# Routing tables from half a batch's counts, tile phases moved three tiles ahead, and GpSimd's sends in pairs

## The chip, the cores and the metric

The kernel runs on one core of a Trainium2 chip. A core has five engines with a queue of instructions each: TensorE (PE, matrix products; PEld is its weight load), VectorE (DVE), ScalarE (ACT), GpSimd (POOL) and SyncE (SP). An instruction starts when those ahead of it in its queue are issued and the semaphores it names have reached their values. The metric is the device time of one execution in microseconds (us), median over the runs. Times inside an execution count from the span's start.

## The reference

Input: 8 batches of 512 tokens with 128 features, float32. Part one is a small recurrent layer, part two a mixture of 8 experts with 2 experts per token, each with a layernorm ahead, a layernorm behind and a residual:

```
h      = relu(inp @ W_in.T + b_in)        # inp = mix*x + (1-mix)*x shifted by a token, x normalised
state  = state*decay + h_t                # a scan over the 512 tokens of a batch
x      = x + layernorm(states @ W_out.T + b_out)
logits = layernorm(x) @ gate_kernel       # top 2 of 8, softmax of the two
y      = (silu(xe @ w0[e]) * (xe @ w1[e])) @ wo[e]     # for both experts of each token
x      = x + layernorm(sum of the two weighted y)
```

Every (token, expert) pair has to be computed: 8192 pairs. The kernel sorts them by expert in DRAM and works on tiles of 128 rows of one expert, 71 tiles in all (64 full ones and up to 7 for the remainders).

## The kernel before

**Part one, the queues before the loop.** Batches 0 to 3 are begun there, in an order written out by hand on each engine: statistics (`start1`), normalise, transpose (`turn1`), mix, times W_in, relu, `scan`, times W_out, statistics (`start2`), `residual`, statistics (`start3`), `normalise3`, transpose (`turn2`), `times_gate`, `top`, `choose`, `ranks` (on PE: a row's place among the rows of its expert, by products of 0/1 matrices), `put` (on DVE: counts of rows by expert, and `place`, the DRAM row of each pair). Beside it ACT rounds w0 and w1 to their high parts (`round_w`) and POOL (w0) and DVE (`split_rest`, w1) subtract these for the low parts.

**Sends.** GpSimd's `send_row(b, n)` scatters 128 normalised rows (token group n // 2, choice n % 2) to their places by an indirect DMA; eight of them make a batch. `send_y(t)` scatters the 128 results of tile t to the pairs' rows. Both stand in POOL's one queue.

**The loop over slots.** Slot t of 76 turns the rows of tile t (`turn_tile`), runs the two first layers of tile t-1, the transpose of tile t-2 and the last layer of tile t-3 on PE, with ACT and DVE (`x_hi`, `x_lo`, silu, product, copies) between them; ACT's `take_y(t - 4)` copies a result out and POOL sends it. Slots come in rounds of 8 (k = t // 8, s = t % 8). In round k, `a_slot(k, s)` of each engine does one step of part one for batch k+4, of routing for batch k+3, sends the rows of batch k+2, and DVE works out the table of phase k+2.

**Phases.** The tiles are taken in 7 phases: 0 to 7, 8 to 15, ..., 40 to 47, 48 to 70. A phase's table (which expert and which DRAM rows each of its tiles has) takes only rows of batches that are counted. Phase p waits on SP for its table and for all rows of batches up to p to have landed (`s_sent`), then SP loads its tiles, up to 16 ahead. The last phase takes what is left, so it needs all eight batches, eight zero rows behind the experts' last rows (`pad_row`) and the spare tiles.

**The end.** From tile 62 on, POOL, DVE and ACT sum the pairs of finished batches, normalise and add them; the last batch's pairs are loaded when all results have landed (`wait_sent(TILES)`), and its sum, statistics, power (POOL), normalising and store end the program.

Of the functions below, `slots`, `send_row`, `send_y`, the `a_slot` of each engine and the loops at the end of each engine's block matter most.

## Time and profile before

| | |
|---|---|
| median of 3 runs (range) | 311.86 us (311.69 to 312.01) |
| profiled execution: device time, span | 311.58 us, 309.7 us |
| PE / DVE / ACT / POOL busy over the span | 81% / 67% / 59% / 57% |
| PE busy from 78 us to 286.4 us | 208.33 of 208.40 us |
| first `turn_tile`, last result sent | 61.97 us, 294.53 us |

The program has three stretches: before the first tile (about 62 us), the tiles (to 286.4 us), and the end (23.3 us). Averages over the span mix them, so each is read by itself.

### The profile page before, as it was taken

To read this page: it belongs to the slowest core of one execution; us is meant where nothing else is said; L and a number is where in the kernel's file an instruction comes from. 1 tells how busy PE (TensorE), PEld (TensorE's weight loads), DVE (VectorE), ACT (ScalarE), POOL (GpSimd) and SP (SyncE) were. 2 spreads that over 40 slices of the span, in tenths; PEclk is the share of its full clock that TensorE was granted. 3 is DMA by queue.
4 is the path that set the end of the run, shared out by engine and by line. 5 is a ranking of instruction groups with operands and counts; after the bars stand their busy time and mean duration, and the time that the engine had idled before them with its cause. 6 is when DMAs were issued, how large, how long until landed. Compare 5 with 4: busy or idle time off the path is not lost.

```text
span 309.7 us, 6818 instructions
## 1 busy us (share of the span) xinstructions
PE 250.9 (81%) x1615; PEld 214.0 (69%) x1615; DVE 206.4 (67%) x926; ACT 181.5 (59%) x439; POOL 175.7 (57%) x197
## 2 busy tenths in 40 slices
PE   0564445269999999999999999999999999999300
PEld 0241432257889888898889888888888888898300
DVE  3789799756587559549656946785653444889672
ACT  3575464416675865757674675566566666677501
POOL 7028377357227865874775687777333333558821
PEclk9995555577999999999999999999999999999855
DMA  5899511131121122113212211432332119020056
GB/s 161 178 384 304 148 56 52 37 79 44 41 66 45 44 71 69 46 54 88 62 44 79 62 45 61 106 115 80 95 80 59 51 39 409 29 79 15 0 152 187
DMA packets 27971, 29.56 MB, mean 95 GB/s; under 512 B 4538, under 2 KB 21148, under 8 KB 27936
## 3 DMA queue, kind: packets, MB, share of 16 engines
q1 hardware_dynamic: 22672, 20.04, 23.0%
q0 software_dynamic: 4544, 8.97, 8.9%
q8 instruction: 16, 0.26, 0.4%
q10 hardware_dynamic: 720, 0.13, 0.2%
q14 instruction: 19, 0.16, 0.2%
HBM read 17.53 MB, written 12.05 MB: 96 GB/s over the span
## 4 chain that ended last, share of the span: by engine, by line
PE 73%; DVE 9%; POOL 5%; DMA 5%; issue 3%; ACT 3%; POOLq 0%; SPq 0%; DVEq 0%; ACTq 0%
PE bank L1568 20%; PE bank L1517 11%; PE bank L1518 11%; PE bank L1519 11%; PE bank L1552 10%; POOL expert_rows L411 3%; PE bank L1512 3%; PE bank L1442 2%; PE bank L1469 2%; DMA sb_early<-pair_rows 1%; DMA sb_x<-in_L_attn_x 1%; DVE sb_early L811 1%; PE bank L1453 1%; PE bank L1434 1%; PE bank L1462 1%
## 5 line engine op out<-in xcount | busy, mean ns | idle before, releaser
L422 POOL DMA_INDIRECT pair_rows<-sb_y_rows,sb_y_pair x71 | 71.0, 1000 | 57.6 <-ACT sb_y_rows L607 38.4
L411 POOL DMA_INDIRECT expert_rows<-sb_row,sb_place x64 | 63.7, 995 | 30.7 <-issue 17.6
L1568 PE MATMUL bank<-sb_w_raw,sb_gatedT 128*128 x568 | 75.1, 275 | 0.2 <-ACT sb_gatedT L597 0.2
L1220 DVE TENSOR_TENSOR sb_w_raw<-bank,sb_w_raw 128x512 f32<-128x512 f32 x71 | 49.0, 690 | 34.1 <-PE bank L1519 23.8
L1568 PEld LDWEIGHTS bank<-sb_w_raw,sb_gatedT 128*128 128x128 f32 x568 | 69.0, 192 | 0.4 <-issue 0.4
L597 ACT ACTIVATE sb_gatedT<-bank 128x512 f32<-128x512 f32 x71 | 42.3, 596 | 35.0 <-PE bank L1552 34.8
L1517 PE MATMUL bank<-sb_w_parts,sb_x_hi 128*128 x142 | 62.8, 442 | 0.0
L1518 PE MATMUL bank<-sb_w_parts,sb_x_lo 128*128 x142 | 56.7, 399 | 0.0
L1519 PE MATMUL bank<-sb_w_parts,sb_x_hi 128*128 x142 | 56.7, 399 | 0.0
L592 ACT ACTIVATE sb_w_raw<-bank 128x512 f32<-128x512 f32 x71 | 42.5, 599 | 7.6 <-PE bank L1519 6.6
L1213 DVE TENSOR_TENSOR sb_x_lo<-bank,sb_x_hi 128x128 fp32r<-128x128 f32 x71 | 20.4, 287 | 36.4 <-ACT sb_x_hi L587 35.9
L1552 PE MATMUL bank<-sb_ident,sb_w_raw 128*128 128x128 f32 x284 | 42.8, 273 | 0.4 <-DVE sb_w_raw L1220 0.4
L587 ACT ACTIVATE sb_x_hi<-bank 128x128 fp32r<-128x128 f32 x71 | 19.6, 277 | 38.8 <-PE bank L1512 38.7
L1552 PEld LDWEIGHTS bank<-sb_ident,sb_w_raw 128*128 128x128 f32 x284 | 34.7, 141 | 9.4 <-issue 0.8
L1519 PEld LDWEIGHTS bank<-sb_w_parts,sb_x_hi 128*128 128x128 f32 x142 | 27.1, 191 | 6.4
L1517 PEld LDWEIGHTS bank<-sb_w_parts,sb_x_hi 128*128 128x128 f32 x142 | 27.6, 194 | 4.6 <-issue 1.2
L1518 PEld LDWEIGHTS bank<-sb_w_parts,sb_x_lo 128*128 128x128 f32 x142 | 27.4, 193 | 3.2
L607 ACT ACTIVATE sb_y_rows<-bank,sb_y_weight 128x128 f32<-128x128 f32 x71 | 25.6, 362 | 0.0
L1512 PE MATMUL bank<-sb_ident,sb_taken_rows 128*128 128x128 f32 x71 | 20.0, 282 | 4.1 <-DMA sb_taken_rows<-expert_rows 4.1
L1442 PE MATMUL bank<-sb_early,sb_w_inT 128*128 128x512 f32 x16 | 11.4, 804 | 9.1 <-DVE sb_early L803 9.1
L261 POOL TENSOR_TENSOR sb_w_parts<-sb_w_raw,sb_w_parts 128x512 fp32r<-128x512 f32 x8 | 9.9, 1265 | 15.3 <-ACT sb_w_parts L554 15.3
L541 ACT ACTIVATE sb_row<-sb_x,sb_nm,sb_rs 128x128 f32<-128x128 f32 x32 | 14.3, 487 | 7.4 <-DVE sb_nm L766 7.4
(177 smaller groups left out, 348.4 us busy)
## 6 DMA issues: line engine op xcount, KB each, us to landing
sb_taken_rows<-expert_rows SPq DMA_DIRECT2D x71, 65.5 KB, 1.9
sb_w_raw<-in_L_ffn_w SPq DMA_DIRECT2D x2, 2048.0 KB, 14.4
sb_w_raw<-pair_rows SPq DMA_DIRECT2D x3, 1024.0 KB, 7.2
out_dram<-sb_x SPq DMA_DIRECT2D x3, 512.0 KB, 6.2
pair_rows<-sb_y_rows,sb_y_pair POOLq DMA_INDIRECT x71, 2.3
sb_x<-in_L_attn_x SPq DMA_DIRECT2D x4, 256.0 KB, 5.8
expert_rows<-sb_row,sb_place POOLq DMA_INDIRECT x64, 2.4
sb_early<-pair_rows SPq DMA_DIRECT2D x2, 512.0 KB, 3.9
```

What stands on the lines that cost most here:

```text
L411: pool.indirect_dma_start(expert_rows[:, :], bass.IndirectOffsetOnAxis(ap=place[b % ROWS][:, k, j:j + 1], axis=0), row[b % ROWS][:, j, :], ...
L422: pool.indirect_dma_start(pair_rows[:, :], bass.IndirectOffsetOnAxis(ap=y_pair[group % 2][:, t % PAIRS:t % PAIRS + 1], axis=0), y_rows[slo ...
L592: act.activation(silu[t % 2][:], p_l1[:], ACT.Silu).then_inc(c["silu"], 1)
L597: act.activation(gatedT[t % 2][:], p_gatedT[:], ACT.Copy).then_inc(c["gatedT"], 1)
L607: act.activation(y_rows[t % Y_SLOTS][:], p_y[t % 2][:, 0:D], ACT.Copy, scale=y_weight[group % 2][:, t % PAIRS:t % PAIRS + 1]).then_inc(c[" ...
L1220: dve.tensor_tensor(gated[t % 2][:], p_l2[:], silu[t % 2][:], ALU.mult).then_inc(c["gated"], 1)
L1512: pe.transpose(p_xeT[:, 0:P], taken_rows[:, t % RING, 0:D], ident[:]).then_inc(c["xeT_ps"], 1)
L1517: pe.matmul(to, x_hi, w_hi, start=True, stop=False)
L1518: pe.matmul(to, x_lo, w_hi, start=False, stop=False)
L1519: return pe.matmul(to, x_hi, w_lo, start=False, stop=True)
L1552: last = pe.transpose(p_gatedT[:, n * P:(n + 1) * P], gated[t % 2][:, n * P:(n + 1) * P], ident[:])
L1568: last = pe.matmul(p_y[t % 2][:, 0:D], gatedT[t % 2][:, n * P:(n + 1) * P], wo.rearrange("p o d -> p (o d)"), start=(n == 0), stop=(n == F ...
```

## The change

**Tables from half a batch.** `ranks` forms, with three more products of 8 columns each, the counts after the first two token groups of a batch, and `put` hands these to the tables (only the last batch still gives its whole count). The table of phase p so takes rows of batches 0 to p-1 and of half of batch p. Each batch has two semaphores for its sends, one per half, and SP waits for only the first half of batch p, save in the last phase, where it waits for both halves of batches 5 to 7.

**Phases three tiles ahead.** They begin at tiles 0, 5, 13, 21, 29, 37 and 45. Rounds are counted by (t + 3) // 8; the first three slots do two steps of round 0 each (steps 0 and 1, 2 and 3, 4 and 5).

**POOL.** In odd slots below 48 it sends two results (of tiles t-5 and t-4) and then, where the slot's step is even, two row groups: a batch's rows go in steps 0, 2, 4 and 6 of its round instead of 0 to 3.

**Order before the loop.** On DVE the second batch's statistics move behind `choose`, `put(2)` and all of `split_rest` move ahead of `scan(3)`; `ranks(2)` moves ahead of the loop on PE; the wait for w1's low part moves from tile 0's first layer to its second.

**The end.** Five groups of powers instead of four; ACT normalises batches 0 to 6 and DVE adds 2 to 6, POOL 0 and 1.

```
--- before.py
+++ after.py
-FULL_TILES = STEP * (PHASES - 1)
+SHIFT = 3
+FULL_TILES = STEP * (PHASES - 1) - SHIFT
...
-FIRST_OLD_TILES = FULL_TILES + STEP
-OLD_TILES = FULL_TILES + STEP + E - 1
+FIRST_OLD_TILES = STEP * PHASES
+OLD_TILES = STEP * PHASES + E - 1
...
+        def first_tile(p):
+            return max(STEP * (p - 1) - SHIFT, 0)
...
-                yield t // STEP, t % STEP, t
+                yield (t + SHIFT) // STEP, (t + SHIFT) % STEP, t
+
+        def steps_of(k, s, t):
+
+            if t < SHIFT:
+                return ((0, 2 * t), (0, 2 * t + 1))
+            return ((k, s),)
+
+        def parts_of(k, s, t, part, of):
+
+            if t < SHIFT:
+                return [(0, 2 * t + part, n) for n in range(of)] if part < 2 else []
+            return [(k, s, part)]
...
                 for b in range(max(0, p - ROWS + 1), p + 1):
-                    sp.wait_ge(s_sent[b % ROWS], sent_by(b))
+                    sp.wait_ge(s_sent[b % ROWS][0], sent_by(b))
+                    if b < p or p == PHASES:
+                        sp.wait_ge(s_sent[b % ROWS][1], sent_by(b))
...
             def a_slot(k, s):
                 b1, b2, sent = k + 4, k + 3, k + 2
-                if s < G:
-                    send_row(sent, K * s)
-                    send_row(sent, K * s + 1)
+                if s % 2 == 0:
+                    send_row(sent, s)
+                    send_row(sent, s + 1)
...
             for k, s, t in slots():
-                a_slot(k, s)
-                send_y(t - 4)
+                if t >= FULL_TILES + 3:
+                    send_y(t - 4)
+                elif t % 2 == 1:
+                    send_y(t - 5)
+                    send_y(t - 4)
+                for step in steps_of(k, s, t):
+                    a_slot(*step)
...
+                if b < B - 1:
+                    for j in (0, 1, G):
+                        pe.matmul(p_rank[:, (G + 1) * E:(G + 2) * E], ones_b[:],
+                                  taken[n][:, j, :], start=(j == 0), stop=(j == G))
...
-            split_rest(4, 6)
-            scan(3)
-            split_rest(6, 8)
-            rest_offset()
+            rest_sums(10, 16)
+            rest_mean_var()
+            mix_rows(3)
+            split_rest(0, 2)
             top(2)
             choose(2)
+            split_rest(2, 4)
+            put(2)
+            split_rest(4, 8)
+            scan(3)
+            rest_offset()
...
-                elif t == FIRST_OLD_TILES + 16:
-                    normalise4(1, 3, 0, G)
+                elif t == FIRST_OLD_TILES + 17:
+                    normalise4(3, 6, 0, G)
```

On VectorE, the end of the queue before the loop, before the change: `sb_w_parts` is the split of w1, the line with `sb_decay_row` is `scan(3)`, `sb_rest_nm` the offsets that ACT waits for to normalise batch 4, `sb_x_lo0` the first step of tile 0.

```order
L261 TENSOR_TENSOR sb_w_parts<-sb_w_raw,sb_w_parts 128x4x128 [waits w_hi]
L261 TENSOR_TENSOR sb_w_parts<-sb_w_raw,sb_w_parts 128x4x128
L811 SCALAR_TENSOR_TENSOR sb_early<-sb_decay_row,sb_early 128x512 [waits a_hidden]
L261 TENSOR_TENSOR sb_w_parts<-sb_w_raw,sb_w_parts 128x4x128 [waits w_hi]
L261 TENSOR_TENSOR sb_w_parts<-sb_w_raw,sb_w_parts 128x4x128
L795 RECIPROCAL sb_rest_rs<-sb_rest_sd 128x16 [waits rest_sd]
L797 SCALAR_TENSOR_TENSOR sb_rest_nm<-sb_rest_mv,sb_rest_rs 128x16 [waits rest_rs]
L858 MAX sb_top8_0<-bank7 128x8 [waits a_gate_ps]
```

The same place after the change, with `put(2)` (`sb_place2`) in it:

```order
L943 TENSOR_REDUCE sb_place2<-sb_place4_0 128x8 [waits a_place4]
L264 TENSOR_TENSOR sb_w_parts<-sb_w_raw,sb_w_parts 128x4x128 [waits w_hi]
L264 TENSOR_TENSOR sb_w_parts<-sb_w_raw,sb_w_parts 128x4x128
L264 TENSOR_TENSOR sb_w_parts<-sb_w_raw,sb_w_parts 128x4x128 [waits w_hi]
L264 TENSOR_TENSOR sb_w_parts<-sb_w_raw,sb_w_parts 128x4x128
L838 SCALAR_TENSOR_TENSOR sb_early<-sb_decay_row,sb_early 128x512 [waits a_hidden]
L822 RECIPROCAL sb_rest_rs<-sb_rest_sd 128x16 [waits rest_sd]
L824 SCALAR_TENSOR_TENSOR sb_rest_nm<-sb_rest_mv,sb_rest_rs 128x16 [waits rest_rs]
L1240 TENSOR_TENSOR sb_x_lo0<-bank0,sb_x_hi0 128x128 [waits c_x_hi]
```

`scan(3)` and the offsets now end the queue before the loop; `top(2)`, `choose(2)` and `put(2)` stand ahead of them.

On GpSimd, the rows of batch 7 (`sb_row1`, the last that are sent) among the results (`sb_y_rows`), before the change, round 5, slots 40 to 44:

```order
L411 DMA expert_rows<-sb_row1,sb_place1 34688x131 [waits a_place]
L411 DMA expert_rows<-sb_row1,sb_place1 34688x131
L422 DMA pair_rows<-sb_y_rows0,sb_y_pair1 8192x128 [waits c_y_pair,c_y]
L411 DMA expert_rows<-sb_row1,sb_place1 34688x131 x2
L422 DMA pair_rows<-sb_y_rows1,sb_y_pair1 8192x128 [waits c_y_pair,c_y]
L411 DMA expert_rows<-sb_row1,sb_place1 34688x131 x2
L422 DMA pair_rows<-sb_y_rows2,sb_y_pair1 8192x128 [waits c_y_pair,c_y]
L411 DMA expert_rows<-sb_row1,sb_place1 34688x131 x2
L422 DMA pair_rows<-sb_y_rows3,sb_y_pair1 8192x128 [waits c_y_pair,c_y]
```

And after it, slots 37 to 43 (the rows with `sb_y_rows2` and `sb_y_rows3` that stand last are tiles 38 and 39, in slot 43):

```order
L428 DMA expert_rows<-sb_row1,sb_place1 34688x131 [waits a_place]
L428 DMA expert_rows<-sb_row1,sb_place1 34688x131
L439 DMA pair_rows<-sb_y_rows2,sb_y_pair0 8192x128 [waits c_y_pair,c_y]
L439 DMA pair_rows<-sb_y_rows3,sb_y_pair0 8192x128 [waits c_y_pair,c_y]
L428 DMA expert_rows<-sb_row1,sb_place1 34688x131 x2
L439 DMA pair_rows<-sb_y_rows0,sb_y_pair1 8192x128 [waits c_y_pair,c_y]
L439 DMA pair_rows<-sb_y_rows1,sb_y_pair1 8192x128 [waits c_y_pair,c_y]
L428 DMA expert_rows<-sb_row1,sb_place1 34688x131 x2
L439 DMA pair_rows<-sb_y_rows2,sb_y_pair1 8192x128 [waits c_y_pair,c_y]
L439 DMA pair_rows<-sb_y_rows3,sb_y_pair1 8192x128 [waits c_y_pair,c_y]
L428 DMA expert_rows<-sb_row1,sb_place1 34688x131 x2
```

Before, the last two rows of batch 7 go in slot 43, five slots ahead of the first tile of the last phase (48). After, they go in slot 43 too, behind the result of tile 39, and that first tile is 45.

On ScalarE, the last results of the end, before the change (`sb_w_raw` and `sb_early` with `sb_nm4` are rows that are normalised):

```order
L625 ACTIVATE sb_w_raw<-sb_w_raw,sb_nm4,sb_rs4 128x128 [waits d_nm]
L625 ACTIVATE sb_w_raw<-sb_w_raw,sb_nm4,sb_rs4 128x128 x3
L607 ACTIVATE sb_y_rows1<-bank5,sb_y_weight1 128x128 [waits y_sent1,c_y_ps]
L607 ACTIVATE sb_y_rows2<-bank4,sb_y_weight1 128x128 [waits y_sent2,c_y_ps]
L633 ACTIVATE sb_early<-sb_early,sb_nm4,sb_rs4 128x128 [waits d_nm]
```

And after it:

```order
L629 ACTIVATE sb_y_rows1<-bank5,sb_y_weight1 128x128 [waits y_sent1,c_y_ps]
L647 ACTIVATE sb_early<-sb_early,sb_nm4,sb_rs4 128x128 [waits d_nm]
L647 ACTIVATE sb_early<-sb_early,sb_nm4,sb_rs4 128x128 x3
L629 ACTIVATE sb_y_rows2<-bank4,sb_y_weight1 128x128 [waits y_sent2,c_y_ps]
L655 ACTIVATE sb_early<-sb_early,sb_nm4,sb_rs4 128x128 [waits d_nm]
```

The normalising of batch 6 now stands between the results of tiles 69 and 70.

## Rows read from the trace of the kernel before

**Rows 1.** Windows: busy us (instructions) of each engine, clock, DMA share, GB/s.

```profile
core 0: us, PE busy (x) PEld busy (x) DVE busy (x) ACT busy (x) POOL busy (x), PEclk, DMA share, GB/s
78.00:286.40 208.40, 208.33 (x1433) 183.63 (x1431) 135.30 (x575) 136.91 (x342) 123.63 (x130) 1.00 0.25 76
286.40:309.70 23.30, 2.70 (x20) 2.33 (x20) 13.51 (x39) 4.85 (x14) 9.82 (x10) 0.61 0.40 113
```

**Rows 2.** Timeline of POOL, first and last send before the loop: start, us, what.

```profile
36.96 1.09 POOL L411 DMA_INDIRECT expert_rows<-sb_row,sb_place  x1 [4.62 <-DVE sb_place L915]
...
56.65 0.97 POOL L411 DMA_INDIRECT expert_rows<-sb_row,sb_place  x1 [0.30 <-issue]
```

**Rows 3.** Chain that ended last, in order of time: start, us, what.

```profile
56.65 2.31 DMA expert_rows<-sb_row,sb_place
...
60.04 1.89 DMA sb_taken_rows<-expert_rows
...
83.42 0.44 PE bank L1552 x4
83.86 0.89 PE bank L1568 x8
84.75 0.79 PE bank L1469 x8
```

**Rows 4.** Timeline of DVE before and at tile 0.

```profile
35.84 0.22 DVE L915 TENSOR_REDUCE sb_place<-sb_place 128x8 int32<-128x64 f32 x1
...
60.21 0.22 DVE L885 TENSOR_REDUCE sb_taken<-sb_taken 128x8 bf16<-128x40 bf16 x1
62.79 0.29 DVE L1213 TENSOR_TENSOR sb_x_lo<-bank,sb_x_hi 128x128 fp32r<-128x128 f32 x1 [2.36 <-ACT sb_x_hi L587]
```

**Rows 5.** Timeline of ACT, batch 4 normalised ahead of tile 0.

```profile
58.38 1.65 ACT L515 ACTIVATE sb_early<-sb_x,sb_rest_nm,sb_rest_rs 128x128 f32<-128x128 f32 x4 [2.42 <-DVE sb_rest_nm L797]
```

**Rows 6.** Timeline of PE, first slots; in brackets idle time ahead and its releaser.

```profile
62.44 0.59 PE L1449 MATMUL bank<-sb_b_parts,sb_ones_b 96*128 96x512 bf16 x1
62.82 1.91 PE L1453 MATMUL bank<-sb_w_outT,sb_early 128*128 128x128 f32 x8
...
69.48 1.09 PE L1434 MATMUL bank<-sb_ident,sb_early 128*128 128x128 f32 x4 [2.58 <-DVE sb_x L826]
...
70.44 0.78 PE L1517 MATMUL bank<-sb_w_parts,sb_x_hi 128*128 x1
...
73.50 0.47 PE L1517 MATMUL bank<-sb_w_parts,sb_x_hi 128*128 x1
...
77.35 0.27 PE L1512 MATMUL bank<-sb_ident,sb_taken_rows 128*128 128x128 f32 x1
```

**Rows 7.** Timeline of POOL, a power of four columns.

```profile
67.13 1.05 POOL L402 TENSOR_TENSOR sb_rs<-sb_sd,sb_minus_half 128x4 f32<-128x4 f32 x1
```

**Rows 8.** Timeline of PE, three of the six products of ranks.

```profile
194.05 0.22 PE L1482 MATMUL bank<-sb_taken,sb_ones_b 128*128 128x24 bf16 x3
```

**Rows 9.** Timeline of PE, the turns of tiles 47 and 48.

```profile
215.37 0.27 PE L1512 MATMUL bank<-sb_ident,sb_taken_rows 128*128 128x128 f32 x1
...
218.20 0.27 PE L1512 MATMUL bank<-sb_ident,sb_taken_rows 128*128 128x128 f32 x1
```

**Rows 10.** Timeline of POOL, batch 7's last row group, and a result (tile 44).

```profile
210.29 0.97 POOL L411 DMA_INDIRECT expert_rows<-sb_row,sb_place  x1 [0.30 <-issue]
...
219.90 0.98 POOL L422 DMA_INDIRECT pair_rows<-sb_y_rows,sb_y_pair  x1 [1.84 <-ACT sb_y_rows L607]
```

**Rows 11.** Timeline of SP, loads of the last phase.

```profile
213.50 8.09 SPq L314 DMA_DIRECT2D sb_taken_rows<-expert_rows  x8
```

**Rows 12.** Timeline of ACT, result of tile 68 copied out.

```profile
287.50 0.35 ACT L607 ACTIVATE sb_y_rows<-bank,sb_y_weight 128x128 f32<-128x128 f32 x1
```

**Rows 13.** Timeline of POOL at the end: an add, and the last result.

```profile
291.74 1.27 POOL L454 TENSOR_TENSOR sb_x<-sb_x,sb_w_raw 128x512 f32<-128x512 f32 x1
...
294.53 0.97 POOL L422 DMA_INDIRECT pair_rows<-sb_y_rows,sb_y_pair  x1 [0.31 <-issue]
```

More of the change, by code:

```diff
@@ L222, in sandwich_kernel @@
         a = {n: sem("a_" + n) for n in names_a.split()}
-        s_sent = [sem(f"rows_sent{n}") for n in range(ROWS)]
+        s_sent = [[sem(f"rows_sent{n}_{half}") for half in range(2)] for n in range(ROWS)]
         rest = {n: sem("rest_" + n) for n in "stats mv sd rs nm".split()}
@@ L536, in normalise3 @@
                     if b >= ROWS:
-                        act.wait_ge(s_sent[b % ROWS], sent_by(b - ROWS))
+                        for half in range(2):
+                            act.wait_ge(s_sent[b % ROWS][half], sent_by(b - ROWS))
                     act.activation(to[:, :, D], token2_f[:, b * G:(b + 1) * G], ACT.Copy)
@@ L1361, in _ @@
                 if k in ROUNDS:
-                    a_slot(k, s, 0)
+                    for part in parts_of(k, s, t, 0, 2):
+                        a_slot(*part)
                 times_gate_curve(t - 1)
@@ L1365, in _ @@
                 if k in ROUNDS:
-                    a_slot(k, s, 1)
+                    for part in parts_of(k, s, t, 1, 2):
+                        a_slot(*part)
                 if FULL_TILES - 5 <= t < FULL_TILES - 5 + B:
@@ L1599, in _ @@
                 two_layers(t - 1)
-                a_slot(k, s, 0)
+                for part in parts_of(k, s, t, 0, 2):
+                    a_slot(*part)
                 chunk_of(t)
@@ L1603, in _ @@
                 last_layer(t - 3)
-                a_slot(k, s, 1)
+                for part in parts_of(k, s, t, 1, 2):
+                    a_slot(*part)
 _INS = ["L0_attn_x", "L0_attn_W_in", "L0_attn_b_in", "L0_attn_W_out", "L0_attn_b_out",
```

184 lines of the change are left out of this document (93 added, 91 removed).

## The prediction

> **What bounds the kernel now.** Read the windows first. From 78 to 286.4 us PE is busy for 208.33 of 208.40 us at the full granted clock [rows 1]: in that stretch nothing can be won by moving waits, and each microsecond in which PE is made to wait is lost. What can move is the stretch before it and the 23.3 us behind it.
>
> Then the chain of waits for the front. It runs through GpSimd's scatters: sixteen sends of batches 0 and 1 follow each other from 36.96 to 56.65 without a wait for work [rows 2], (56.65 - 36.96) / 15 = 1.31 us apart. The last lands 2.31 us after its start; the load of tile 0 starts at 60.04 and takes 1.89 [rows 3]; PE turns tile 0 at 61.97. So SP and the load cost 61.93 - 58.96 = 3.0 us behind a landing.
>
> Third, the timelines of DVE and PE at the front. DVE works on to 60.43, nearly as late as POOL's sends land [rows 4]. In the first slots PE is not yet the bound: it waits 2.58 us for batch 3's residual, and afterwards runs at the lower clock level [rows 6].
>
> **The change, part by part.** The sum is made against the profiled execution, 311.58 us (span 309.7 and 1.9 around it), 0.28 below the median.
>
> *Fewer sends ahead of tile 0.* Tile 0 needs 12 sends instead of 16. `put(0)` also comes earlier, since batch 1's statistics and half of those of batches 4 to 7 no longer stand before `top(0)`; replaying DVE's queue I get place(0) at 33.7 instead of 36.06 [rows 4]. Then the ninth send waits for place(1), about 45.3, and with the 0.9 us between a place and its first send (36.06 to 36.96) the twelfth starts at 46.1 + 3 x 1.31 = 50.0 and lands at 52.3; tile 0 could be turned at 52.3 + 3.0 = 55.3. Without the earlier place it is 36.96 + 11 x 1.31 + 2.31 + 3.0 = 56.7. The old wait goes, by 5 to 7 us.
>
> *What is late next: DVE's queue.* All of the work that DVE did before the loop is still there, and `put(2)` is added: 0.7 us (its neighbour `put(0)` ends at 36.06, having begun after the rank products at 35.3). DVE's waits in my replay (for roots, logits, states) come out as long as before, only elsewhere. So DVE's queue ends at 60.43 + 0.7 = 61.1, with at most 2 us less if the waits shrink and 1 more if they grow. At its end stand now `scan(3)`, to 60.8, and the offsets, to 61.2, which used to be followed by `top(2)` and `choose(2)`. Two things hang on them.
> First, ACT normalises batch 4 ahead of tile 0's `x_hi`, 1.65 us [rows 5]: x_hi ends at 63.2, x_lo starts at 63.3, against 62.79 now [rows 4]. Tile 0 begins no earlier although its rows lie there for 8 us.
> Second, W_out of batch 3 can't start before `scan(3)`: 60.9, and takes 2.3 (62.44 to 64.73 [rows 6]), to 63.2. DVE's counts (0.6, they stand first) and statistics (1.4) end at 65.3; POOL's power, free of the sends that stand ahead of it now, 1.4 [rows 7], 66.7; residual 1.1, 67.9. PE's `turn1(4)` waits for that. It stands in slot 0 now, ahead of tile 0's layers; before it began at 69.48, and tile 0's layers ran in the wait ahead of it.
> From there: `turn1(4)` and the turn of tile 1, 1.0; tile 0's layers at the lower clock 2.7, to 71.6; W_in of batch 4 0.9; tile 1's layers 1.5, to 74.0. Slot 2 then has two steps, and `turn2(3)` waits for ACT, which has three rows (1.3), x_hi, relu and a fourth row (1.5) behind an offset at 72.5: 75.2, a wait of 1.2. Then turn2 and the transpose of tile 0 0.44 each, W_out 0.89, logits 0.79 [rows 3]: slot 3 starts at 77.8.
> Now slot 4 starts at 77.35 [rows 6]. At 77.8 the changed kernel owes the work of slot 3, layers 1.41, transpose 0.44, last layer 0.89 and a turn, 2.8 in all, and is ahead by turn2, W_out and logits of batches 3 and 4, 2.1. **Front: 77.8 + 2.8 - 2.1 - 77.35 = +1.1.** Bounds: -2 (DVE's waits shrink as far as they can) to +3 (another wait of slot 2's size in slots 0 to 4).
>
> *Three products more per `ranks`.* Four of batches 3 to 6 lie in PE's full stretch. Three such products show 0.22 with their drain [rows 8]; 0 to 4 x 0.22 = 0.9, I take **+0.3**, since the neighbours overlap.
>
> *The last phase.* Here is the largest term. A slot without part one is 218.20 - 215.37 = 2.83 us [rows 9]. Batch 7's last two row groups stand in POOL's queue in slot 43 behind the result of tile 39, and that can go only after ACT copied it in slot 43: a result starts 219.90 - 218.20 = 1.70 after its slot [rows 9, 10]. So the last row group starts at 1.70 + 2 x 1.31 = 4.3 after the start of slot 43. SP's first load came 213.50 - 210.29 = 3.21 after that group's start [rows 10, 11], the load takes 1.89 [rows 3]: tile 45 is there 9.4 after slot 43 began. PE wants it after two slots, 5.7. **PE stands 3.7 us**, with nothing to do instead, since `turn_tile(45)` is first in slot 45 and the layers of tile 44 are behind it. Before, tile 48 was wanted at 218.20 and was there at 213.50 + 1.89 = 215.4, 2.8 early: the sends stood in the same slot, the tile three slots later. The earlier phases don't have this wait: they need only rows sent in steps 0 and 2. Bounds: 2.4 (the last group right behind the result, not two sends later) to 5.7 (a landing 2 us slower).
>
> *The clock behind that wait.* After the 2.58 us in which PE stood at 66.9, the next products ran at half speed, 0.78 for what takes 0.47 at 73.50, over 3.5 us from 69.48 to 73.0 [rows 6]: work for 1.8 us. A longer wait at tile 45 should do the same. **+1.6**, between 0 (the level stays) and 2.0.
> The Trainium skill (TensorE: Matmul & The Clock Gate, "HAM oscillation") says the same of waits for a DMA: a PE that waits long enough between bursts is put back to the half clock and pays for the way up each time. By the rule the term is there, without it the sum is 1.6 less; the trace agrees with it at 69.48, though after a front at the half clock, not after 140 us at the full one.
>
> *The end.* POOL's add of 1.27 between the results of tiles 68 and 69 goes [rows 13]. But the copy of tile 70's result now stands on ACT behind batch 6's normalising, and that waits for DVE's offsets, these for POOL's power, this for the send of tile 68's result. That copy ends at 287.85 [rows 12], its send runs from 288.7 to 289.7, sums and power 1.4 (291.1), offsets 0.2, four rows 1.65, copy 0.35, 0.85 to the send: 294.2, against 294.53. So nothing comes of the removed add. Besides, in slots 65 to 70 DVE waits in its queue for POOL's power in the slot where it is asked for, one slot earlier than now, and ACT normalises whole batches ahead of `x_hi`: by the replay slots 68 and 70 end 0.5 and 1.0 late. **+1.0**, from -1.4 (the add, and no wait) to +3.
>
> Sum: 1.1 + 0.3 + 3.7 + 1.6 + 1.0 = +7.7. 311.58 + 7.7 = 319.3, and 0.28 for the median: **319.6 us**.
>
> **Rivals.**
> *The earlier rows pay.* If DVE's queue is not what tile 0 waits for, PE starts it at 55.3, 6.7 us sooner; with 0.3, 3.7 and no loss of clock or at the end, 311.9 - 6.7 + 4.0 = 309.2. It decides from x_lo of tile 0 at about 57 us on. For it: the chain names the sends, not DVE. Against it: DVE is busy to 60.43 today, and its work grows [rows 4].
> *No wait at tile 45.* If the last rows were sent early enough after all (POOL never held by a result), 3.7 and 1.6 go: 314.3. For it: before the change POOL's sends ran in a row, without such waits. Against: a result can't go before its copy [rows 10], and now it stands ahead of the rows.
> *The clock stays high through the wait:* 318.0. For it: PE has then been busy for over 100 us, and at 66.9 it had not. Against: a shorter wait was enough there [rows 6].
> *The end crowds further:* the chain power, offsets, normalising, copy, send now runs through three engines for each of five groups; if each costs PE a microsecond, 323.
> That the tables have too few full tiles with half counts can't be: 3 x 512 pairs counted, at most 127 left over for each of 8 experts, leaves over 4 full tiles, so 5 for the first phase, and each later one adds 8.
>
> **How the numbers follow.** The forecast with its wait at tile 45 and the clock falling 45%, with the clock staying 20%, an end that crowds further 8%; no wait at tile 45 12%; the earlier rows pay 15%, of which about two thirds end below 311.2 and the others between there and 316. Forecast's own range 317 to 322. The range reaches down to 314, where the waitless case lies, and up to 322. A measurement of this kernel can tell 0.2% (0.6 us) from no change. Faster 0.10, within 0.2% 0.03, slower 0.87.
>
> **What would show it.** Right: place(0) near 34 and the twelfth send near 50; tile 0's rows loaded by 55 and PE's turn long before x_lo at 62 to 64; slot 3 starting at 76 to 79; PE idle for 3 to 5 us at the turn of tile 45, released by the load, with the last group of rows about 4.3 after slot 43 began; products of twice the length behind it; the last result sent within 2 us of its place counted from PE's end. Wrong: x_lo of tile 0 before 58, no idle time of PE between tile 5 and tile 66, or a table (not a row) that tile 45 waits for.

## The result and the profile after

| | before | predicted | after |
|---|---|---|---|
| median, 10 runs each | 311.87 us | 319.6 (314.0 to 322.0) | **324.83 us** (323.78 to 325.48) |
| ratio after / before, 95% interval | | | 1.0409 [1.0388, 1.0429] |
| profiled execution, span | 311.58, 309.7 | | 325.24, 323.3 |

Slower, as forecast, but by 13.0 us instead of 7.7, and outside the range. Windows of the kernel after, columns as in [rows 1]: the slots from tile 3 to the turn of tile 45, that wait and what follows it, the tiles behind them up to tile 68, the end from tile 70 on.

```profile
79.54:214.30 134.76, 133.49 (x935) 117.16 (x934) 91.45 (x433) 88.21 (x219) 91.76 (x96) 1.00 0.24 65
214.30:227.11 12.81, 8.69 (x40) 7.55 (x39) 3.16 (x7) 3.46 (x8) 3.01 (x4) 0.73 0.24 63
227.11:286.69 59.58, 59.58 (x402) 52.92 (x401) 31.31 (x106) 38.14 (x95) 22.15 (x23) 1.00 0.29 95
293.37:323.30 29.93, 8.59 (x59) 7.30 (x57) 12.10 (x38) 11.44 (x30) 11.91 (x13) 0.72 0.33 92
```

From 227 to 287 us PE is busy without a gap, as it was before. What is new is the second row: PE busy for 8.69 of 12.81 us, at a mean granted clock of 0.73, in the middle of a stretch that had no idle time. And PE stands still for 1.27 us in the first.

**The front.** PE, then VectorE; `[rows 4, 6]` are the rows before.

```profile
56.91 0.45 PE L1546 MATMUL bank<-sb_ident,sb_taken_rows 128*128 128x128 f32 x1
62.12 0.61 PE L1480 MATMUL bank<-sb_b_parts,sb_ones_b 96*128 96x512 bf16 x1 [4.76 <-DVE sb_early L838]
69.16 1.09 PE L1465 MATMUL bank<-sb_ident,sb_early 128*128 128x128 f32 x4 [4.73 <-DVE sb_x L853]
79.54 0.31 PE L1546 MATMUL bank<-sb_ident,sb_taken_rows 128*128 128x128 f32 x1
```

```profile
60.79 1.27 DVE L838 TENSOR_TENSOR_SCAN sb_early<-sb_decay_row,sb_early 128x512 f32<-128x512 f32 x1
62.24 0.18 DVE L824 SCALAR_TENSOR_TENSOR sb_rest_nm<-sb_rest_mv,sb_rest_rs 128x16 f32<-128x16 f32 x1
64.29 0.29 DVE L1240 TENSOR_TENSOR sb_x_lo<-bank,sb_x_hi 128x128 fp32r<-128x128 f32 x1 [1.88 <-ACT sb_x_hi L609]
```

Tile 0 is turned 5.1 us earlier than before, and then PE stands twice for nearly 5 us: W_out waits for `scan(3)`, `turn1(4)` for batch 3's residual. Tile 0's `x_lo` comes 1.5 us later than before.

**A slot with `ranks`** (slot 20, turn at 136.79): the first and the last of its products, the transposes behind them, the next turn; then two of these lines in the same slot of the kernel before (slot 23, turn at 141.46).

```profile
138.30 0.18 PE L1507 MATMUL bank<-sb_taken,sb_ones_b 128*128 128x8 bf16 x1
138.51 0.18 PE L1520 MATMUL bank<-sb_taken,sb_ones_b 128*128 128x32 bf16 x1
138.86 0.63 PE L1588 MATMUL bank<-sb_ident,sb_w_raw 128*128 128x128 f32 x4 [0.17 <-issue]
140.22 0.27 PE L1546 MATMUL bank<-sb_ident,sb_taken_rows 128*128 128x128 f32 x1
```

```profile
142.98 0.18 PE L1476 MATMUL bank<-sb_taken,sb_ones_b 128*128 128x8 bf16 x1
143.15 0.64 PE L1552 MATMUL bank<-sb_ident,sb_w_raw 128*128 128x128 f32 x4
```

All of `ranks` lies within 0.4 us, yet the transposes start 0.56 after its start (before 0.17), and the gap waits for nothing that these lines show ("issue"; e4 finds what stands in it). Such slots last 3.41, 3.85, 3.43, 3.42 and 3.38 us; before they lasted 3.04 or 3.05. The products of `ranks` themselves start 1.51 us behind the turn, and did so before too. What comes later is the step they need, the last of `choose` on VectorE, after and before:

```profile
137.78 0.22 DVE L912 TENSOR_REDUCE sb_taken<-sb_taken 128x8 bf16<-128x40 bf16 x1
```

```profile
142.05 0.23 DVE L885 TENSOR_REDUCE sb_taken<-sb_taken 128x8 bf16<-128x40 bf16 x1
```

It ends 1.21 us behind the turn instead of 0.82.

**Tile 45.** GpSimd, SyncE and PE around it (the counterparts of [rows 9 to 11]).

```profile
210.36 0.99 POOL L439 DMA_INDIRECT pair_rows<-sb_y_rows,sb_y_pair  x1 [0.39 <-issue]
211.66 1.42 POOL L428 DMA_INDIRECT expert_rows<-sb_row,sb_place  x1 [0.30 <-DVE sb_y_pair L1263]
213.38 0.96 POOL L428 DMA_INDIRECT expert_rows<-sb_row,sb_place  x1 [0.30 <-issue]
```

```profile
216.66 4.78 SPq L329 DMA_DIRECT2D sb_taken_rows<-expert_rows  x5
```

```profile
218.58 0.45 PE L1546 MATMUL bank<-sb_ident,sb_taken_rows 128*128 128x128 f32 x1 [4.12 <-DMA sb_taken_rows<-expert_rows]
218.71 0.79 PE L1551 MATMUL bank<-sb_w_parts,sb_x_hi 128*128 x1
222.28 1.92 PE L1604 MATMUL bank<-sb_w_raw,sb_gatedT 128*128 x8
223.99 0.42 PE L1546 MATMUL bank<-sb_ident,sb_taken_rows 128*128 128x128 f32 x1
227.11 0.27 PE L1546 MATMUL bank<-sb_ident,sb_taken_rows 128*128 128x128 f32 x1
```

The last row group stands behind a result, starts at 213.38, and the load that it releases ends PE's wait at 218.58. Slot 45 then lasts 5.41 us instead of 2.83 and slot 46 3.12: the eight products of the last layer take 1.92 us, with the full clock 1.06.

**The end.** PE's turns of tiles 69 and 70, and its last transposes.

```profile
290.40 0.33 PE L1546 MATMUL bank<-sb_ident,sb_taken_rows 128*128 128x128 f32 x1 [0.70 <-DVE sb_x_lo L1240]
293.37 0.27 PE L1546 MATMUL bank<-sb_ident,sb_taken_rows 128*128 128x128 f32 x1
300.65 0.66 PE L1588 MATMUL bank<-sb_ident,sb_w_raw 128*128 128x128 f32 x4 [1.02 <-DVE sb_w_raw L1247]
```

Slot 68 lasts 3.71 us and slot 69 2.97, before 2.83 and 2.84.

**The sum**, from the starts of slots in the two profiled executions (each slot by its turn):

| term | predicted | measured | from |
|---|---|---|---|
| front | +1.1 | +2.3 | tile 45 wanted at 214.30 instead of 209.70, +4.6, less the next row |
| slots with `ranks` | +0.3 | +2.3 | five slots, 0.33 to 0.81 longer |
| wait at tile 45 | +3.7 | +4.3 | 218.58 - 214.30 |
| clock behind it | +1.6 | +2.9 | slots 45 and 46, 5.41 + 3.12 - 2 x 2.83 |
| the end | +1.0 | +1.8 | slots 68, 69: 1.0; behind the last result's send 15.97 instead of 15.17 |
| sum | +7.7 | +13.6 | span 323.3 - 309.7 |

The two medians differ by 13.0; the table is of two single executions. The front is what remains of 4.6: taken directly, slot 4 starts 2.6 us behind its place in the kernel before (the start of slot 7 less three slots of 2.83), and 0.3 of that come back by tile 45.

### The profile page after: what moved, and what is told of

Its sections match the earlier page's. It is cut to its first block, busy times and chain, and to the rows that moved or that the text cites. A ratio compares the mean times of both kernels' runs of the same rounds, so it can differ in the third digit from the quotient of the medians.

```text
span 323.3 us, 6876 instructions
## 1 busy us (share of the span) xinstructions
PE 257.8 (80%) x1636; PEld 218.7 (68%) x1636; DVE 202.2 (63%) x917; ACT 187.1 (58%) x451; POOL 177.9 (55%) x197
## 4 chain that ended last, share of the span: by engine, by line
PE 67%; DVE 12%; ACT 6%; issue 4%; DMA 4%; POOL 4%; POOLq 0%; DVEq 0%; SPq 0%; ACTq 0%
PE bank L1604 17%; PE bank L1551 10%; PE bank L1553 10%; PE bank L1552 10%; PE bank L1588 9%; PE bank L1546 2%; PE bank L1484 2%; PE bank L1500 2%; ACT sb_row L563 2%; ACT sb_early L536 2%; DVE sb_early L838 1%; PE bank L1465 1%; PE bank L1473 1%; DVE sb_w_parts L264 1%; DMA sb_early<-pair_rows 1%
## 5 line engine op out<-in xcount | busy, mean ns | idle before, releaser
L439 POOL DMA_INDIRECT pair_rows<-sb_y_rows,sb_y_pair x71 | 72.3, 1019 | 73.5 <-ACT sb_y_rows L629 50.4
L428 POOL DMA_INDIRECT expert_rows<-sb_row,sb_place x64 | 64.6, 1010 | 25.1 <-issue 17.3
L1604 PE MATMUL bank<-sb_w_raw,sb_gatedT 128*128 x568 | 75.9, 277 | 0.0
L1604 PEld LDWEIGHTS bank<-sb_w_raw,sb_gatedT 128*128 128x128 f32 x568 | 69.9, 194 | 0.1
L264 POOL TENSOR_TENSOR sb_w_parts<-sb_w_raw,sb_w_parts 128x512 fp32r<-128x512 f32 x8 | 10.9, 1389 | 14.4 <-ACT sb_w_parts L576 14.4
L1546 PEld LDWEIGHTS bank<-sb_ident,sb_taken_rows 128*128 128x128 f32 x71 | 10.9, 153 | 6.4 <-issue 5.5
```

The costliest lines, as they stand in the source:

```text
L428: pool.indirect_dma_start(expert_rows[:, :], bass.IndirectOffsetOnAxis(ap=place[b % ROWS][:, k, j:j + 1], axis=0), row[b % ROWS][:, j, :], ...
L439: pool.indirect_dma_start(pair_rows[:, :], bass.IndirectOffsetOnAxis(ap=y_pair[group % 2][:, t % PAIRS:t % PAIRS + 1], axis=0), y_rows[slo ...
L1546: pe.transpose(p_xeT[:, 0:P], taken_rows[:, t % RING, 0:D], ident[:]).then_inc(c["xeT_ps"], 1)
L1604: last = pe.matmul(p_y[t % 2][:, 0:D], gatedT[t % 2][:, n * P:(n + 1) * P], wo.rearrange("p o d -> p (o d)"), start=(n == 0), stop=(n == F ...
```

## The experiments

Each is the kernel after with the edit shown, unless said otherwise. Intervals are of the ratio to the kernel before.

### The wait at tile 45 and the clock (e1, e5, e2, e6)

**e1.** In the last round, rows ahead of results.

```
+                if k == B - 3:
+                    for step in steps_of(k, s, t):
+                        a_slot(*step)
                 if t >= FULL_TILES + 3:
                     send_y(t - 4)
...
-                for step in steps_of(k, s, t):
-                    a_slot(*step)
+                if k != B - 3:
+                    for step in steps_of(k, s, t):
+                        a_slot(*step)
```

> Kernel after, but in the last round (tiles 37 to 44) GpSimd sends batch 7's rows ahead of the results of its slot. The last row group then starts about 4.3 us after the start of slot 41, 1.4 us before slot 43, instead of 4.7 after slot 43; tile 45 is loaded 3.7 us after the start of slot 43 and wanted 5.7 after it. Theory (the order in GpSimd's queue makes PE wait at tile 45, and that wait drops the clock): PE's wait of 4.3 us goes, and with it the 2.9 us that slots 45 and 46 lost at the lower clock: 324.8 - 7.2 = 317.6 us. Rival (slots 45 and 46 are slow for another reason, such as the loads of the last phase): only the wait goes, 320.5 us. Rival (tile 45 waits for its table or its pads, not for rows): no change, 324.8.

319.74 us [1.0228, 1.0271]: 5.1 less, between the theory and its rival. GpSimd's queue ran on without a pause, so the last row group started at 209.01 and not at 207; it also took 3.85 us to land instead of 2.29. PE's turns of tiles 45 and 46:

```profile
215.97 0.30 PE L1550 MATMUL bank<-sb_ident,sb_taken_rows 128*128 128x128 f32 x1 [1.53 <-DMA sb_taken_rows<-expert_rows]
218.91 0.27 PE L1550 MATMUL bank<-sb_ident,sb_taken_rows 128*128 128x128 f32 x1
```

PE still waited 1.53 us, but slot 45 then lasted 2.94: the longer wait had cost the clock, the shorter did not.

**e5.** Rows in steps 0 to 3 of that round and ahead of the slot's result, as before the change.

```
+                if sent == B - 1 and s < G:
+                    send_row(sent, K * s)
+                    send_row(sent, K * s + 1)
+                elif sent < B - 1 and s % 2 == 0:
...
-                if t >= FULL_TILES + 3:
+                if k == B - 3:
+                    a_slot(k, s)
+                if t > FULL_TILES - STEP:
                     send_y(t - 4)
```

> Kernel after, but batch 7's eight row groups go as before the change, two in each of steps 0 to 3 of the last round (tiles 37 to 40) and ahead of the result of their slot, and from tile 38 on each slot sends one result. The first experiment took the two last row groups ahead of the results and still left a wait of 1.5 us, as GpSimd's queue ran without a pause and the last row group started at 209.0. Now twelve sends at 1.27 us follow each other from 192.2, the last row group starts at about 206.3, is landed at 208.6 and tile 45 is loaded at 211.6; PE wants it at 214.3. Theory (wait and clock both come from the order of these sends): PE does not wait at tile 45, slot 45 lasts 2.83, and 4.3 + 2.9 = 7.2 us go: 317.6. Rival (a result that is sent later makes ScalarE wait for its buffer and PE with it): a part of it comes back in slots 38 to 45, 319 to 321.

317.95 us [1.0184, 1.0222], 6.9 less. GpSimd's last row group and PE's turn of tile 45:

```profile
206.38 0.96 POOL L428 DMA_INDIRECT expert_rows<-sb_row,sb_place  x1 [0.31 <-issue]
```

```profile
214.21 0.27 PE L1552 MATMUL bank<-sb_ident,sb_taken_rows 128*128 128x128 f32 x1
```

No idle time stands ahead of the turn, and slot 45 lasts 2.83. The spans differ by 7.2, which is wait and clock of the table together: both come from the order of these sends.

**e2, e6.** Products that nobody reads, 32 and then 16, on PE ahead of the turn of tile 45.

```
+                if t == FULL_TILES:
+                    for n in range(32):     (e6: 16)
+                        pe.matmul(p_xeT[:, P:2 * P], ident[:], ones_f[:], start=True, stop=True)
                 turn_tile(t)
```

> Kernel after, with 32 products of 128x128 float32 that nobody reads, of about 0.11 us each, put on PE ahead of the turn of tile 45: about 3.5 of the 4.3 us of the wait are filled with work, and the rows come as late as before. Theory (the slow slot 45 is the clock level that fell because PE stood still): the wait for the rows stays, slot 45 lasts 2.83 us instead of 5.41, 324.8 - 2.9 = 321.9 us. Rival (slot 45 is slow for another reason than the idle time): 324.8 or more.

> Kernel after, with 16 unread products of 128x128 float32 on PE ahead of the turn of tile 45. The 32 of the second experiment took 7.2 us (0.22 each), more than wait and slow stretch together, so that its time could not separate them, though its slot 45 had 2.85 us behind the turn. 16 take 3.6 us, less than the wait of 4.3. Theory (the lower clock comes from standing still): rows as late as before, 0.7 us of wait left, slot 45 at 2.83, 324.8 - 2.9 = 321.9. Rival (the clock falls for another reason): 324.8.

e2: 325.01 us [1.0397, 1.0441]; I had priced a float32 product at half of what it takes, and 7.31 us of filling replaced 4.3 of wait and 2.9 of slow clock to the tenth, which told nothing by its time, though slot 45 lasted 2.84 there. e6: 322.55 us [1.0333, 1.0373], 2.3 less. PE in e6:

```profile
214.02 3.74 PE L1637 MATMUL bank<-sb_ones_f,sb_ident 128*128 128x128 f32 x32
218.17 0.33 PE L1546 MATMUL bank<-sb_ident,sb_taken_rows 128*128 128x128 f32 x1 [0.41 <-DMA sb_taken_rows<-expert_rows]
219.76 0.60 PE L1588 MATMUL bank<-sb_ident,sb_w_raw 128*128 128x128 f32 x4
221.09 0.27 PE L1546 MATMUL bank<-sb_ident,sb_taken_rows 128*128 128x128 f32 x1
```

The rows come about as late as in the kernel after (218.2 against 218.6), but slot 45 takes 2.92 us: work that is of no use, done during the wait, kept the upper level. So the clock term is caused by standing still, and is apart from the wait.

### The front (e3, e8)

**e3.** On VectorE:

```
             choose(2)
-            split_rest(2, 4)
-            put(2)
-            split_rest(4, 8)
             scan(3)
             rest_offset()
+            put(2)
+            split_rest(2, 8)
```

> Kernel after, with scan(3) and the offsets of batches 4 to 7 moved on VectorE to right behind choose(2), ahead of put(2) and of three quarters of the split of w1; nothing is left out. Theory (the front is set by the order and the length of VectorE's queue, not by the sends): scan(3) runs from 56.6 instead of 60.8, x_lo of tile 0 at 62.5 instead of 64.3, turn1(4) at 67.4 instead of 69.2, and the total falls by 1.5 to 2, to 323.0 us. Rival (the sends or the load of tile 0 set it): no change, 324.8.

322.80 us [1.0323, 1.0369], 2.0 less. PE's `turn1(4)`:

```profile
67.20 1.09 PE L1464 MATMUL bank<-sb_ident,sb_early 128*128 128x128 f32 x4 [7.04 <-DVE sb_x L853]
```

`scan(3)` ran from 56.57, `x_lo` of tile 0 at 62.34, `turn1(4)` at 67.20: the theory's numbers within 0.2. Nearly all of the front's 2.3 us is the order of VectorE's queue.

**e8.** Tile 0 waits for all sixteen row groups again.

```
-                    if b < p or p == PHASES:
+                    if b < p or p in (1, PHASES):
```

> Kernel after, with one wait more on SyncE: the first phase waits for all sixteen row groups of batches 0 and 1, as before the change, and not for twelve. Tile 0's rows are then loaded about 5 us later, at 61 instead of 56. Theory (VectorE's queue and what hangs on it sets the first slots, and the earlier rows buy nothing there): x_lo of tile 0 at 64.3 and turn1(4) at 69.2 as without it, total 324.8, within 0.5. Rival (the sends set the front, and the earlier rows already gain something): 3 to 5 us slower, 328 to 330.

324.96 us [1.0404, 1.0450], the same. PE in e8:

```profile
61.53 0.47 PE L1546 MATMUL bank<-sb_ident,sb_taken_rows 128*128 128x128 f32 x1 [4.41 <-DMA sb_taken_rows<-expert_rows]
62.17 0.61 PE L1480 MATMUL bank<-sb_b_parts,sb_ones_b 96*128 96x512 bf16 x1 [0.16 <-DVE sb_early L838]
69.20 1.09 PE L1465 MATMUL bank<-sb_ident,sb_early 128*128 128x128 f32 x4 [4.72 <-DVE sb_x L853]
```

Tile 0 comes 4.6 us later, W_out and `turn1(4)` 0.05: in the kernel after, what the half counts make early at tile 0 is not used.

### The slots with ranks (e4)

```
                 two_layers(t - 1)
+                chunk_of(t)
                 for part in parts_of(k, s, t, 0, 2):
                     a_slot(*part)
-                chunk_of(t)
```

> Kernel after, with PE's read of a tile's chunk number (a register load) ahead of the products of ranks instead of behind them. Theory (in the slots with ranks PE's sequencer now waits for the last choose of VectorE, which comes 0.4 us later in its slot since the shift by three tiles put the pair work of every fourth tile ahead of choose, and the register load behind that wait holds back the transposes): the gap of 0.2 to 0.6 us ahead of the transposes of five slots goes, 324.8 - 1.2 = 323.6 us, and a slot with ranks lasts about 3.15 instead of 3.4 us. Rival (the three added products cost that time): no change, 324.8, and the gap stays.

321.58 us [1.0291, 1.0334], 3.25 less, more than expected. The same slot as above:

```profile
136.87 0.18 PE L1507 MATMUL bank<-sb_taken,sb_ones_b 128*128 128x8 bf16 x1
137.08 0.18 PE L1520 MATMUL bank<-sb_taken,sb_ones_b 128*128 128x32 bf16 x1
137.11 0.64 PE L1588 MATMUL bank<-sb_ident,sb_w_raw 128*128 128x128 f32 x4
138.48 0.27 PE L1546 MATMUL bank<-sb_ident,sb_taken_rows 128*128 128x128 f32 x1
```

The gap is gone, though `choose` ends as late as in the kernel after. The five slots last 3.04 to 3.12 us, together 2.0 shorter; against 3.05 before, some 0.3 are left for the products of four of them. Up to the turn of tile 44 the kernel gained 2.24 (0.3 of it in slots 1 to 3). The other 1.0 is luck at tile 45: slots 45 and 46 took 4.53 and 2.84 instead of 5.41 and 3.12, so less time passed at the lower clock, and no run shows why; e3 and e7 show 5.17 and 5.40 for slot 45.

So the term is a register load. `chunk_of` reads a number from SBUF into a register of PE, in the queue behind `ranks`. The profile has it among PE's queue instructions (count, shortest, middle and longest time in ns, first and last start); the load and the last of the two register steps behind it, in slot 20 of the kernel after:

```profile
L1562 PEldq TENSOR_LOAD <-sb_tile_chunk_i x1: 308/308/308, 138.1 to 138.1; - x1
L1562 PEldq SEQ_ASSERT  x1: 18/18/18, 138.7 to 138.7; - x1
```

And the load in slot 23 of the kernel before:

```profile
L1527 PEldq TENSOR_LOAD <-sb_tile_chunk_i x1: 302/302/302, 142.3 to 142.3; - x1
```

In both it starts about 0.1 us behind the end of `choose` (138.00, 142.28), which `ranks` ahead of it in the queue waits for. Before, load and steps were over at 142.9, while products of the layers ran until 143.1. Now they end at 138.7, when those products and `ranks` are done, and the transposes wait for them. In slot 12 `choose` ends 1.46 us behind the turn and the load takes 0.48: that slot lasts 3.85. `choose` ends later in its slot because the shift by three tiles puts the pair work of every fourth tile (four short steps, 0.55 us, from 136.56 here) ahead of it: slots with t % 4 == 3 used to be those with `ranks` themselves, now they are those in which VectorE's queue has `choose`. No run moves the pair work; this is read from the queue and the trace. The Trainium skill (DMA: Bandwidth & Descriptors, "Latency and other measured facts") gives a `tensor_load` a floor of about 600 ns. Load and register steps together take that here, 138.1 to 138.7, while the load by itself is recorded with 0.31 us.

### The end (e7, e13, e15)

**e7.** The end as before the change: `SD_GROUPS`, the slots of powers, normalising and adds, the engines that do them, the order of the stores.

> Kernel after, with the end as before the change: four groups of powers, ScalarE normalising batches 0 to 3, GpSimd adding 0 to 3, VectorE normalising and adding 4 to 6, in the slots that they had. Theory (the new end costs PE 1.0 us in slots 68 to 70, and 0.8 us behind the last send): slots 68 to 70 last 2.83 each again, and the total falls by 1.0 to 1.8, to 323.0 to 323.8. Rival (the new end frees GpSimd for the last result and pays for its stalls): the last result is sent 1.0 to 1.3 later after tile 70 than now, 324.8 to 325.1.

322.77 us [1.0343, 1.0384], 2.1 less; the span 1.4 less. Slots 68 and 69 lasted 2.83 each, the last result was sent at 306.03 instead of 307.33. Taking an add from GpSimd's queue brought nothing, as the prediction had it, and the new chain costs PE 1.1 us.

**e13, e15.** What is left is behind the last store. In all kernels made from the one after, 4.1 us pass from the end of SyncE's last store issue to the end of the span (the tail), in the kernel before 309.7 - (297.14 + 9.06) = 3.5. e13 is the kernel *before* with two semaphores per ring place, and waits for both; e15 is e12 (below) with eight semaphores fewer. One line of e13, then two of e15:

```
+        s_sent = [[sem(f"rows_sent{n}_{half}") for half in range(2)] for n in range(ROWS)]
...
-        rest = {n: sem("rest_" + n) for n in "stats mv sd rs nm".split()}
+        s_rest, s_rest_sd = sem("rest"), sem("rest_sd")
```

> Kernel before, with one part of the change alone: two semaphores for each ring place of the sends, one per half of a batch (three more in all); SyncE and ScalarE wait for both halves, so that every wait ends when it did. In all kernels that come from the changed one, 4.05 to 4.14 us lie between the end of SyncE's last store issue and the end of the span; in the kernel before 3.50. Theory (the three added semaphores make the tail longer): 4.1 us of tail, span 310.3, total 312.4. Rival (the tail comes from elsewhere, such as the length of a program's code): tail 3.5, total 311.9.

> The kernel of the four edits with the shorter front and no subtraction on GpSimd (311.7 us, tail of 4.10 us behind the last store's issue), with eight semaphores fewer: steps of GpSimd and of VectorE that follow each other in one queue count up one semaphore instead of having one each. No instruction of work is added, moved or left out. Theory (the tail goes with the number of semaphores, 0.18 us each by the run with three more): tail 4.10 - 8 x 0.18 = 2.7 us, total 310.3, below the kernel before (311.7 to 311.9). Rival (the tail has two fixed lengths, or the layout sets it): tail 3.5 or 4.1, total 311.1 to 311.7.

SyncE's last issues in e13 (span 309.1) and in e15 (span 310.8):

```profile
295.95 9.12 SPq L351 DMA_DIRECT2D out_dram<-sb_x  x5
```

```profile
297.40 9.29 SPq L367 DMA_DIRECT2D out_dram<-sb_x  x5
```

e13: 312.22 us [1.0005, 1.0033], tail 4.0, as the theory said. e15: 311.89 us [0.9986, 1.0018], tail 4.1: eight fewer change nothing. So the tail does not simply go with the number of semaphores; three more in the kernel before came with 0.5 us, and why stays open.

### Putting it together (e9, e10, e11, e12, e14)

**e9.** The edits of e3, e4, e5 and e7 in one kernel.

> Kernel after with four edits of the earlier experiments together: scan(3) and the offsets early on VectorE, the register load ahead of ranks on PE, batch 7's rows early on GpSimd, the end as before the change. Theory (the loss of 13.0 us is made of separate terms: front 2.9, of which 2.0 came back with scan(3) early; register loads in the slots with ranks 2.2; wait at tile 45 and clock behind it 6.9; end 1.4 to 2.1): 324.8 - 2.0 - 2.2 - 6.9 - 1.7 = 312.0, within 0.5 of it, level with the kernel before (311.8). Rival (the terms share time, a wait that is removed shows up in the next one): 314 to 316.

312.63 us [1.0020, 1.0045]: 12.2 of the 13.0 us are back, 0.3% are left. It is 0.6 above the sum that was expected, just outside its 0.5: to that extent the terms add up, and none takes the place of another.

**e10, e11.** e9, and at the front the statistics of batch 3, its residual and its power moved ahead, and two of VectorE's eight subtractions given to GpSimd; e11 with e8's wait for all sixteen groups.

```
+            for n in (6, 7):       (GpSimd, behind its sixteenth send)
+                start, size = w_split(W_SPLITS // 2 + n // 2)
+                pool.wait_ge(s_w_hi, W_SPLITS)
+                last = subtract_hi(pool, start + n % 2 * size // 2, size // 2)
```

> The kernel of the four edits, and four more at the front: the statistics of batch 3 stand ahead of the loop on VectorE, between quarters of the split of w1; the last quarter of that split (two subtractions of 512 columns) is done by GpSimd behind its sixteenth send; the power of batch 3's second statistics stands ahead of batch 2's first two row groups on GpSimd; residual(3) stands ahead of the first step of the table. Nothing is left out. Theory (the front waits for VectorE's queue and for the chain scan, W_out, statistics, power, residual, not for the sends): turn1(4) at 64.3 instead of about 67.3, PE starts slot 1 about 2.9 us earlier, 312.0 - 2.9 = 309.1 us. Rival (GpSimd's subtractions slow VectorE's down or another wait takes the place): no gain, 312.

> The kernel of the run before it in this list (four edits and a shorter front), but SyncE waits for all sixteen row groups of batches 0 and 1 ahead of tile 0, as before the change. In the kernel after, this wait cost nothing (324.96 against 324.83). Theory (the earlier rows were worth nothing only because VectorE was late; with a shorter front PE would stand at the turn of tile 0, at 61.5, ahead of W_out of batch 3 that could start at 58): 2 to 3 us slower than that kernel, about 312. Rival (the earlier rows never matter): the same time as that kernel.

e10: 313.67 us [1.0043, 1.0087], 1.0 slower than e9 where 2.9 less were expected. VectorE and GpSimd in e10, and the same scan in e12:

```profile
56.52 4.18 DVE L848 TENSOR_TENSOR_SCAN sb_early<-sb_decay_row,sb_early 128x512 f32<-128x512 f32 x1
```

```profile
57.12 2.49 POOL L264 TENSOR_TENSOR sb_w_parts<-sb_w_raw,sb_w_parts 128x512 fp32r<-128x512 f32 x2
```

```profile
56.65 1.21 DVE L843 TENSOR_TENSOR_SCAN sb_early<-sb_decay_row,sb_early 128x512 f32<-128x512 f32 x1
```

Beside GpSimd's subtractions the scan takes 4.18 us and ends 1.1 after them; without them, in e12, 1.21. The Trainium skill (SBUF — State Buffer, "Who interferes with whom") says that a VectorE instruction with two inputs in SBUF contends with a GpSimd instruction that reads SBUF. It also says that the order of issue decides which of the two is blocked. The first agrees. The second does so only in part: this scan, recorded from 56.52, was held by subtractions that start at 57.12, while at 22.46 of the same run another scan took its usual 1.19 us and the subtraction that starts with it 2.25 instead of 1.27. What decides, no run shows. e11: 315.37 us [1.0102, 1.0146], 1.7 slower than e10 and not 2 to 3: in e10 the held scan lets W_out start only at 60.76, 1.8 ahead of e11, where W_out stands behind the turn of tile 0 and starts at 62.55.

**e12, e14.** e9 with e10's front, but all subtractions on VectorE, the last quarter behind tile 0's `x_lo`; e14 with e8's wait.

```
             put(2)
+            split_rest(2, 4)
+            start2(3)
+            split_rest(4, 6)
...
                 if s == 0 and part == 0:
+                    if k == 0:
+                        residual(b2)
+                        start3(b2)
+                        split_rest(6, 8)
```

> The kernel of the four edits with a shorter front, this time without any subtraction on GpSimd: VectorE does scan(3), put(2), one quarter of the split, the statistics of batch 3 and another quarter ahead of the loop, and in slot 0 behind x_lo of tile 0 the residual and the third statistics of batch 3, then the last quarter of the split; the power of batch 3's second statistics stands ahead of batch 2's first two row groups on GpSimd. Nothing is left out. Theory (in the run before, GpSimd's two subtractions of 2.5 us held scan(3), which took 4.18 us instead of 1.27; without them the chain scan, W_out, statistics, power, residual sets the front): scan(3) at 56.5 to 57.8, turn1(4) at 64.5 instead of about 67.3, slot 2 at 69.2 instead of 72.1, total 312.6 - 2.9 = 309.7, below the kernel before (311.6). Rival (scan(3) is slow for its place, not for GpSimd): scan(3) ends at 60.7 again and the total is 313 or more. Rival (the split that is now behind x_lo holds the second layer of tile 0): a wait of PE of 1 to 2 us in slot 1, 311.

> The kernel of the four edits with the shorter front and no subtraction on GpSimd (311.7 us), but SyncE waits for all sixteen row groups of batches 0 and 1 ahead of tile 0, as before the change. Theory (earlier rows are worth what VectorE's queue leaves of them): PE turns tile 0 at 61.6 instead of 57.05, W_out of batch 3 starts at 62.1 instead of 57.9 and with it the statistics, power, residual and turn1(4): 3 to 4 us slower, 315. Rival (nothing comes of the earlier rows here either): 311.7.

e12: 311.70 us [0.9985, 1.0016], level with the kernel before, 2 us above what I expected: `scan(3)` and W_out came where the theory had them, `turn1(4)` at 65.20 (64.5 expected), but PE waited 0.40 for the split, 0.52 for the mix and 0.46 for ScalarE's rows in slots 1 and 2. It is the fastest version found, but its interval holds 1: it is not shown to be faster than the kernel before. e14: 315.83 us [1.0119, 1.0163]. PE in e14:

```profile
61.60 0.48 PE L1551 MATMUL bank<-sb_ident,sb_taken_rows 128*128 128x128 f32 x1 [4.44 <-DMA sb_taken_rows<-expert_rows]
62.46 0.61 PE L1485 MATMUL bank<-sb_b_parts,sb_ones_b 96*128 96x512 bf16 x1 [0.38 <-issue]
69.73 1.09 PE L1470 MATMUL bank<-sb_ident,sb_early 128*128 128x128 f32 x4 [4.96 <-DVE sb_x L858]
```

With a short VectorE queue the same wait that cost nothing in e8 costs 4.1 us: now PE stands at tile 0's turn, and W_out and `turn1(4)` follow 4.5 later. Rows from half a batch are worth 4.1 us in this order of VectorE's queue, 1.7 in that of e10 and nothing in that of the kernel after.

## Why the prediction was right and wrong

- **Fewer sends ahead of tile 0: right.** The twelfth send started at 50.80 (50.0 predicted), tile 0 was turned at 56.91, 5.1 us earlier, inside the 5 to 7.
- **VectorE's queue is what is late next: right, too small.** +2.3 instead of +1.1, inside the bounds. `x_lo` came 1.0 later than worked out, `turn1(4)` 1.3: VectorE's queue ended at 62.4 and not at 61.2. That is 2.0 us behind the kernel before: 1.4 are busy time (49.73 us up to there instead of 48.35; 0.7 were priced) and 0.6 waits. Slot 3 started at 79.54, outside the 76 to 79 named as a sign. Two sizes behind `turn1(4)` were wrong and nearly cancelled, which is luck: W_in of batch 4 took 1.7 us at the lower clock, priced at 0.9, and the wait of slot 2 was 0.22, priced at 1.2. That the order of VectorE's queue makes this term, and not the sends, e3 and e8 show. The rival "the earlier rows pay" falls with e8, and e14 says when it would have held.
- **Three products more per `ranks`: the step that failed.** The products cost about the 0.3 that they were priced at. But the step counted only what stands in the diff, +0.3, and the slots with `ranks` lost 2.3. That the shift by three tiles makes other periodic work (every fourth tile) meet the steps of the round in other slots, and that a register load behind `ranks` loses its cover by that, was not seen: 2.0 us more. It is not a priced term of the wrong size but a term that was missing; e4 shows it.
- **The wait at tile 45: right.** Place, releaser and order were as said; 4.3 against 3.7, since the last group started 4.74 after slot 43 began (4.3 predicted). e5 removes it.
- **The clock behind the wait: right mechanism, wrong size.** 2.9 against 1.6, beyond the bound of 2.0. It was read from one low stretch of the kernel before, 3.5 us long, at a front whose clock had been low until 66; behind tile 45 PE's products ran at the lower level from 218.6 to about 224.6. In e6, where PE was kept at work, it is gone. The rule of the Trainium skill that the prediction weighed (TensorE: Matmul & The Clock Gate, "HAM oscillation") held after 140 us at full clock too.
- **The end: right for PE's slots** (1.0), and for the send, which stands 13.96 us behind the turn of tile 70 where it stood 13.93. The 0.8 behind the send were not foreseen: 0.2 in the load of the last pairs, 0.6 behind the last store, open after e13 and e15.

Of the 5.9 us between 7.7 and 13.6, 2.0 were a term that was missing, 1.2 the front, 1.3 the clock, 0.6 the wait and 0.8 the end. No one of them explains that the time lies outside the range: without the missing term the median would be about 322.8, without the error of the clock too about 321.5. The range was also narrower than its own terms: their upper bounds add up to +14.6, the range ends at +10.1. It allowed for the errors one by one; that all went the same way, I had not.

## What to carry to other kernels

When a change shifts one periodic schedule against another, lay both periods over each other and look at each slot where they now meet: what used to end just ahead of a wait may end behind it, and a register load or another short step that had been hidden under a long queue of work comes into the open. Work that is made ready earlier is worth what the next resource in line lets through, so replay that queue first; here the same early rows were worth nothing and, after a reordering, 4 us. A wait in the middle of a busy TensorE stretch costs its length and then the way back to the full clock, so count both.
